# Own places for the first tiles' K and V, another order of the front, and weight pieces by columns, in an attention and feed-forward kernel

## The chip, the cores and the metric

The kernel runs on one core of a Trainium2 chip. The metric is the device time in microseconds of one execution of the program. Each core has the engines TensorE (PE in the profile), VectorE (DVE), ScalarE (ACT), GpSimd (POOL) and SyncE (SP); each runs its own list of instructions in order, and they meet at semaphores. Transfers are issued by SP and ScalarE and carried by 16 DMA engines.

## The reference

One transformer layer on x of shape (2, 4096, 512). The attention is a linear memory that learns while it reads: 16 heads of 32, and blocks of 16 tokens in order.

```python
k = rope(x @ Wk.T);  v = x @ Wv.T              # 16 heads of 32
W = eye(32)                                    # per sequence and head
for kc, vc in blocks_of_16_tokens:             # in order
    z = kc @ W
    W = W - kc.T @ (z - vc) * 2 / (16 * 32)
x1 = layernorm(x + (layernorm(zs) * ln_gamma + ln_beta) @ Wo.T)
h  = silu((x1 @ gate_w.T) * gate_s) * ((x1 @ up_w.T) * up_s)     # 1408 wide
out = layernorm(x1 + (h @ down_w.T) * down_s)
```

Everything is float32. The gate, up and down weights are drawn from -1, 0 and 1.

## The kernel before, in words

**Tiles.** A tile n is 128 tokens of both sequences (b = 0, 1); there are 32 tiles. Eight blocks of a tile make eight scan steps. For fast float32 products an operand is kept as a high and a low part; a projection of one half tile (`project`, L768) is twelve matmuls of 128x512: four chunks of the 512 inputs, and high x high, high x low, low x high in each. For the feed-forward only x is split; the weights are used as they are if the low 16 bits of all of them are zero, which the kernel finds out itself: VectorE takes a maximum over each of twelve weight pieces (`weigh`, L1089), GpSimd reduces it over partitions, and TensorE branches on the result to one of two programs (`rest`) before the first feed-forward unit.

**Ticks and slots.** The program of every engine is written as ticks t = -1 to 35 of 16 slots s. In tick t TensorE projects K and V of tile t (b = 1) and of tile t + 1 (b = 0), scans tile t - 1, does the output projection and norm of tile t - 2 and the feed-forward of tiles t - 2 and t - 3. Scan step i has slots 2i and 2i + 1: `scan_z` (L740, z = K W), then on VectorE `scan_err` (L1017, z - V), on ScalarE `save_z` (L560, writes z over the V rows), on TensorE `scan_state` (L757), and on VectorE `step_state` (L1027). Within a slot the order of the statements in each engine's `tick` is the order of its program. The front is ticks -1 to 2 up to slot 14 of tick 2 (`FFN_SLOT`), where the branch stands.

**K and V.** VectorE rotates K (`rotate`, L1004 and L1009) into `k_tok`, GpSimd adds the halves (L484), ScalarE copies V out (L589). They go through DRAM (`store_k` L345, `store_v` L341 to `k_scr`, `v_scr`) and come back as rows by scan step: eight loads of 32 KB for a half of K and eight for a half of V (`load_k_half0` and so on, L306; for tiles 0 and part of 1 ScalarE's `load_v_rows`, L627). Every tile uses the same place in `k_scr` and `v_scr`, so a store of V waits until the rows of the tile before have landed. K is also turned for the scan: by TensorE for tiles 0 to 2, else by VectorE and through `kT_scr`.

**z.** z of a tile goes to `z_scr` in three stores (`store_z` L288: steps 0 to 3, 4 to 6, 7) and comes back by token in sixteen loads (`load_z`, L297) into `z_tok`. VectorE takes its statistics (L942) and normalizes it (L956) in the tick after the scan. The turned z is split and projected with wo (`project_o`); then `add_o` (L1074) adds x, loaded by `load_x` (L395) and biased by GpSimd (`add_bias`, L513).

**Queue of SP.** One list per tick, with waits in it; what stands behind a wait is issued after it.

**Weights.** wk, wv, wo come in by SP and are split by ScalarE (L556) and VectorE (L986). The feed-forward weights are first copied in DRAM (`copy_ffn`, L646) and then loaded (`load_ffn`, L653), both issued by ScalarE between its other work, in four pieces of each of the three matrices; a piece of gate or up is 128 rows of 1408, a piece of down 384 rows of 512.

## Time and profile before

| | us |
|---|---|
| median of 3 runs (lowest to highest) | 1942.27 (1934.59 to 1945.26) |
| profiled execution, its own time | 1946.0 |
| its span, first to last instruction | 1944.2 |
| TensorE busy in the span | 1852.8 |
| VectorE, GpSimd, ScalarE busy | 1186.0, 638.4, 547.9 |

The mean granted TensorE clock was 0.983 of full speed. Busy times are sums over the span and don't say what the end waits for; the stages and waits further down do.

### The profile page before, as it was taken

The numbers are of one execution on the slowest core, as the hardware profiler recorded it, in microseconds if no ns is written. First come the engines' busy times: TensorE is split into PE (matmuls) and PEld (weight loads), VectorE is DVE, ScalarE is ACT, GpSimd is POOL, SyncE is SP. The second block draws the span as 40 slices with busy tenths as digits, with TensorE's granted clock in tenths as the row PEclk, the third lists the DMA queues.
The fourth block names the chain that finished last, engine by engine and source line by source line (L and its number), as shares of the span: only waits on it lengthen the run. The fifth ranks groups of instructions, "written<-read, shape, count | busy, mean of one in ns | idle before, by whom it ended". The sixth has DMA issues, their size and how long they took to land.

```text
span 1944.2 us, 60610 instructions
## 1 busy us (share of the span) xinstructions
PE 1852.8 (95%) x25792; PEld 1478.3 (76%) x25792; DVE 1186.0 (61%) x2612; ACT 547.9 (28%) x1236; POOL 638.4 (33%) x775
## 2 busy tenths in 40 slices
PE   6569999999999999999999999999999999999887
PEld 4348777877877777877777787777878878777676
DVE  3555666666666656666665666666666666666643
ACT  2113222232223232322223232222322232322222
POOL 1113333333333333333333333333333333333333
PEclk9779999999999999999999999999999999999999
DMA  7674554455444455545445545444554544555310
GB/s 265 201 222 134 152 151 129 140 166 165 140 147 147 141 146 162 157 144 155 127 144 161 164 143 159 148 130 141 165 167 139 151 147 137 148 153 150 93 55 23
DMA packets 302512, 287.26 MB, mean 148 GB/s; under 512 B 42784, under 2 KB 252320, under 8 KB 302112
## 3 DMA queue, kind: packets, MB, share of 16 engines
q1 hardware_dynamic: 295968, 265.26, 46.0%
q10 hardware_dynamic: 6272, 18.09, 2.7%
q8 instruction: 205, 3.36, 0.7%
q14 instruction: 67, 0.55, 0.1%
HBM read 152.65 MB, written 139.20 MB: 150 GB/s over the span
## 4 chain that ended last, share of the span: by engine, by line
PE 76%; DVE 9%; DMA 7%; SPq 4%; ACT 2%; issue 2%; ACTq 0%; POOL 0%; POOLq 0%; DVEq 0%
PE gu_acc L787 30%; PE work L768 24%; PE down_acc L799 13%; PE scan_acc L740 4%; PE scan_acc L757 3%; DVE x_tok L956 2%; SPq L306 2%; DMA z_scr<-v_rows 2%; DVE hid L1032 2%; DMA landed<-x1T_scr 2%; DVE turned L961 2%; DVE state L1027 1%; DMA landed<-zT_scr 1%; SPq L350 1%; ACT hid L571 1%
## 5 line engine op out<-in xcount | busy, mean ns | idle before, releaser
L500 POOL TENSOR_TENSOR hid_lo<-hid,hid_hi 128x256 fp32r<-128x256 f32 x352 | 263.0, 747 | 629.9 <-ACT hid_hi L581 629.8
L787 PE MATMUL gu_acc<-x_hi,gw 128*128 128x256 f32 x1372 | 375.2, 306 | 8.7 <-DVE hid L1032 3.2
L571 ACT ACTIVATE hid<-gu_acc,gate_scale 128x256 f32<-128x256 f32 x343 | 162.6, 474 | 765.6 <-PE gu_acc L787 765.4
L1032 DVE SCALAR_TENSOR_TENSOR hid<-gu_acc,up_scale,hid 128x256 f32<-128x256 f32 x343 | 165.5, 483 | 300.5 <-ACT hid L571 300.5
L787 PE MATMUL gu_acc<-x_lo,gw 128*128 128x256 f32 x1372 | 339.5, 280 | 0.0
L787 PE MATMUL gu_acc<-x_hi,uw 128*128 128x256 f32 x1372 | 338.8, 280 | 0.0
L787 PE MATMUL gu_acc<-x_lo,uw 128*128 128x256 f32 x1372 | 338.0, 279 | 0.0
L1027 DVE SCALAR_TENSOR_TENSOR state<-scan_acc,half_step,state 128x256 f32<-128x256 f32 x512 | 223.5, 478 | 170.2 <-PE scan_acc L757 164.9
L787 PEld LDWEIGHTS gu_acc<-x_hi,gw 128*128 128x128 f32 x1372 | 258.0, 188 | 44.9 <-DVE hid L1032 18.7
L799 PE MATMUL down_acc<-dw,hid_hi 128*128 128x512 f32 x704 | 282.0, 401 | 2.4 <-POOL hid_lo L500 2.2
L799 PE MATMUL down_acc<-dw,hid_lo 128*128 128x512 f32 x704 | 279.1, 396 | 0.0
L787 PEld LDWEIGHTS gu_acc<-x_lo,gw 128*128 128x128 f32 x1372 | 259.0, 189 | 0.4
L787 PEld LDWEIGHTS gu_acc<-x_hi,uw 128*128 128x128 f32 x1372 | 258.2, 188 | 0.0
L787 PEld LDWEIGHTS gu_acc<-x_lo,uw 128*128 128x128 f32 x1372 | 258.0, 188 | 0.0
L768 PE MATMUL work<-wk,fm 128*128 128x512 f32 x756 | 202.9, 417 | 11.1 <-DVE fm L1078 11.1
L768 PE MATMUL work<-wo,fm 128*128 128x512 f32 x768 | 196.6, 405 | 7.8 <-DVE x_tok L1074 4.5
L581 ACT ACTIVATE hid_hi<-hid 128x256 fp32r<-128x256 f32 x352 | 146.9, 417 | 139.7 <-DVE hid L1032 138.4
L768 PE MATMUL work<-wv,fm 128*128 128x512 f32 x696 | 180.1, 401 | 4.2 <-DVE k_sin L1009 4.2
L560 ACT ACTIVATE v_rows<-scan_acc 128x256 f32<-128x256 f32 x256 | 97.6, 381 | 292.6 <-DVE err L1017 283.2
L768 PEld LDWEIGHTS work<-wk,fm 128*128 128x128 f32 x756 | 141.4, 195 | 47.3 <-DVE fm L1078 11.5
L768 PEld LDWEIGHTS work<-wo,fm 128*128 128x128 f32 x768 | 141.0, 190 | 41.1 <-issue 5.0
L740 PEld LDWEIGHTS scan_acc<-state,k_cols 64*32 64x32 f32 x8192 | 75.9, 107 | 124.2 <-issue 97.8
(121 smaller groups left out, 2230.4 us busy)
## 6 DMA issues: line engine op xcount, KB each, us to landing
x_fm<-xT SPq DMA_DIRECT2D x64, 256.0 KB, 3.4
k_scr<-k_tok SPq DMA_DIRECT2D x32, 512.0 KB, 6.6
k_rows<-k_scr SPq DMA_DIRECT2D x512, 32.0 KB, 2.1
z_scr<-v_rows SPq DMA_DIRECT2D x32, 512.0 KB, 3.5
z_tok<-z_scr SPq DMA_DIRECT2D x512, 32.0 KB, 1.8
x_tok<-x SPq DMA_DIRECT2D x32, 512.0 KB, 5.7
out<-x_tok SPq DMA_DIRECT2D x31, 512.0 KB, 3.4
v_rows<-v_scr SPq DMA_DIRECT2D x488, 32.0 KB, 2.0
```

What stands on the lines that cost most here:

```text
L306: sp.dma_start(place[:, i0:i0 + NS // 2, :], scr[b, i0 * MB:i0 * MB + P // 2, hg * P:(hg + 1) * P] .rearrange("(i t) c -> t i c", t=MB)).t ...
L500: pool.tensor_tensor(hid_lo[m % RING][:], hid[m % 2][:], hid_hi[m % RING][:].bitcast(F32), ALU.subtract).then_inc(hid_lo_ready, 1)
L560: act.activation(v_rows[:, i].rearrange("p a (r c) -> p a r c", r=2), z_acc.rearrange("p r (a c) -> p a r c", a=2), ACT.Copy).then_inc(z_s ...
L571: act.activation(hid[m % 2][:], gu_bank(n, m)[:, 0:TOK], ACT.Silu, scale=gate_scale[:, m:m + 1]).then_inc(silu_done, 1)
L581: act.activation(hid_hi[m % RING][:], hid[m % 2][:], ACT.Copy).then_inc(hid_hi_ready, 1)
L740: mm = pe.matmul(z_acc[j * HEAD:(j + 1) * HEAD, r, odd * 2 * HEAD:(odd + 1) * 2 * HEAD], lhsT=k_cols[k, i // 2, g, i % 2, :], rhs=state[k, ...
L757: mm = pe.matmul(step_acc[q, j, :], lhsT=k_rows[k, i, q], rhs=err[k, :, h, :], start=True, stop=True, skip_group_check=True, tile_position ...
L768: mm = pe.matmul(acc[:], lhsT=fm[p_x][:, c, b, :], rhs=w[p_w][:, c, :], start=(c == 0 and k == 0), stop=(c == NC - 1 and k == 2))
L787: mm = pe.matmul(gu_bank(n, m)[:, k * TOK:(k + 1) * TOK], lhsT=w[:, c, m * P:(m + 1) * P].bitcast(dt), rhs=part[:, c].bitcast(dt), start=( ...
L799: mm = pe.matmul(down_acc[b][:], lhsT=part[m % RING][:, b * P:(b + 1) * P].bitcast(dt), rhs=dw[:, m, :].bitcast(dt), start=(m == 0 and par ...
L1027: dve.scalar_tensor_tensor(part, step_acc.rearrange("p j (o e) -> p j o e", o=2), half_step[:, e:e + 1], part, ALU.mult, ALU.add).then_inc ...
L1032: dve.scalar_tensor_tensor(hid[m % 2][:], gu_bank(n, m)[:, TOK:2 * TOK], up_scale[:, m:m + 1], hid[m % 2][:], ALU.mult, ALU.mult).then_inc ...
```

## The change

Tile 2 is projected within tick 1, beside the first scan, and tile 3 (b = 0) in tick 2, all of it ahead of the branch. K and V of tiles 1 and 2 get buffers of their own (`k_half`, `v_half`), and `k_scr`, `v_scr`, `kT_scr` a place for each tile; K is stored in two transfers; waits for reuse of the places go. Tile 2's K is turned by VectorE and through DRAM as later tiles are. SP's list is written out for ticks 0 to 2: the sixteen loads of z of tile 0 move to tick 2 behind its last store, the rows of V of tile 1 come by SP. The statistics of z of tile 0 move from slot 0 to slot 3 of tick 2. wo is scaled by ScalarE, the low part of x of tile 2 taken by GpSimd, x of tile 3 loaded by ScalarE. Pieces of gate and up become 352 columns of all 512 rows; their copies and loads and the weighings come at other slots.

```diff
-WEIGHED = {(1, 13): (0,), (1, 15): (1,), (2, 1): (2,), (2, 3): (3,), (2, 6): (4,), (2, 8): (5,), (2, 10): (6,), (2, 11): (7,),
-           (2, 12): (8,), (2, 13): (9, 10, 11)}
-EARLY_TICKS = 3
-HALF_UNITS = {1: (0, 2), 2: (2, NC)}
+WEIGHED = {(1, 5): (0,), (1, 8): (1,), (1, 12): (2,), (1, 14): (3,), (2, 0): (4,), (2, 2): (5,), (2, 5): (6,), (2, 8): (7,),
+           (2, 10): (8,), (2, 11): (9,), (2, 12): (10,), (2, 13): (11,)}
+FRONT = 3
+BY_PE = 2
+K, V = 0, 1
+HALVES = ((0, 2), (2, NC))
+FIRST_UNITS = ((K, 1, 1), (V, 1, 1), (K, 2, 0), (V, 2, 0), (K, 2, 1), (V, 2, 1))
 LAST = NT - 1
-LONE = 1
...
-        k_scr = nc.dram_tensor("k_scr", [BATCH, P, DM], F32, kind="Internal").ap()
-        v_scr = nc.dram_tensor("v_scr", [BATCH, P, DM], F32, kind="Internal").ap()
+        k_scr = nc.dram_tensor("k_scr", [NT, BATCH, P, DM], F32, kind="Internal").ap()
+        v_scr = nc.dram_tensor("v_scr", [NT, BATCH, P, DM], F32, kind="Internal").ap()
         z_scr = nc.dram_tensor("z_scr", [NS, P, 2, P], F32, kind="Internal").ap()
-        kT_scr = nc.dram_tensor("kT_scr", [HQ, HEAD, HQ, NG, HEAD], F32, kind="Internal").ap()
+        kT_scr = nc.dram_tensor("kT_scr", [NT, HQ, HEAD, HQ, NG, HEAD], F32, kind="Internal").ap()
...
-        PIECES = [(w, c, c + 1) for w in (gw, uw) for c in range(NC)] + [(dw, c, min(c + 3, NM)) for c in range(0, NM, 3)]
+        QUARTER = INTER // NC
+        PIECES = ([w[:, :, c * QUARTER:(c + 1) * QUARTER] for w in (gw, uw) for c in range(NC)]
+                  + [dw[:, c:min(c + 3, NM), :] for c in range(0, NM, 3)])
...
-        v_tok = [sb("v_tok", [P, DM]), k_sin]
+        v_tok = sb("v_tok", [P, DM])
...
-        hid = [sb(f"hid{i}", [P, TOK]) for i in range(2)]
+        hid_both = sb("hid", [P, 2, TOK])
+        hid = [hid_both[:, i, :] for i in range(2)]
...
         def v_bank(n, b):
-            return (gu_acc, down_acc[1])[b] if n == 0 else down_acc[0] if n < EARLY_TICKS else work
+            return (gu_acc, down_acc[1])[b] if n == 0 else down_acc[0] if n < FRONT else work
+
+        def k_half(n, b):
+            if n < FRONT and n % 2:
+                return v_tok[:] if b == 0 else hid_both[:].rearrange("p a t -> p (a t)")
+            return k_tok[:, b, :]
+
+        def v_half(n, b):
+            if n == 0 or n >= FRONT:
+                return (v_tok, k_sin)[b][:]
+            if n % 2:
+                return landed[:].rearrange("p h g t -> p (h g t)")[:, b * DM:(b + 1) * DM]
+            return x_tok[:, b, :]
 
         def k_by_dma(n):
-            return n >= EARLY_TICKS
+            return n >= BY_PE
 
         def kT_before(n):
-            return max(0, n - EARLY_TICKS)
+            return max(0, n - BY_PE)
...
-                    sp.wait_ge(rows_in[0], 256 * n)
-                    sp.wait_ge(rows_in[1], 256 * n)
-                sp.dma_start(v_scr[b], v_tok[b][:]).then_inc(v_stored, 16)
+                if b == 0:
+                    sp.wait_ge(v_stored, 32 * n)
+                sp.dma_start(v_scr[n, b], v_half(n, b)).then_inc(v_stored, 16)
 
             def store_k(n):
-                sp.wait_ge(k_ready, 2 * n + 2)
-                sp.dma_start(k_scr.rearrange("b t f -> t b f"), k_tok[:]).then_inc(k_stored, 16)
+                sp.wait_ge(k_stored, 32 * n)
+                for b in range(BATCH):
+                    sp.wait_ge(k_ready, 2 * n + b + 1)
+                    sp.dma_start(k_scr[n, b], k_half(n, b)).then_inc(k_stored, 16)
...
             def store_kT(n):
                 sp.wait_ge(k_turned, 2 * n + 2)
-                sp.wait_ge(kT_in, 16 * n)
-                store_turned(kT_scr, kT_stored)
+                store_turned(kT_scr[n], kT_stored)
...
             def load_x(n):
                 if n == 0:
-                    sp.wait_ge(w_low, 2 * NC)
+                    sp.wait_ge(v_stored, 32 * FRONT)
                 else:
...
             def tick(t):
-                sc, o, y = t - 1, t - 2, t - 4
-                if within(sc) and sc >= 1:
-                    load_k_half1(sc)
-                if within(sc) and sc >= 1:
-                    load_v_half1(sc)
-                if within(t):
...
-                if within(t):
-                    store_k(t)
-                    store_v(t, 1)
-                if t == 0:
-                    load_k_half0(t)
-                    load_k_half1(t)
-                if within(sc):
-                    store_z(sc, 0, NS // 2)
...
-                if within(sc):
-                    store_z(sc, NS // 2, NS - 1)
-                    load_z(sc, NS // 2, NS - 1, 32)
-                    store_z(sc, NS - 1, NS)
-                    load_z(sc, NS - 1, NS, 48)
-                if t == 1:
-                    load_x_fm(t + 2)
+                sc, o, y, n = t - 1, t - 2, t - 4, t
+                if t == -1:
...
+                elif t == 1:
+                    store_v(1, 0)
+                    store_k(1)
+                    store_v(1, 1)
+                    load_k_half0(1)
+                    store_z(0, 0, NS // 2)
+                    store_v(2, 0)
+                    load_v_half0(1, 0)
+                    load_v_half0(1, 1)
+                    store_k(2)
+                    store_v(2, 1)
+                    store_z(0, NS // 2, NS - 1)
+                    store_kT(2)
+                    store_z(0, NS - 1, NS)
+                elif t == 2:
+                    load_z(0, 0, NS, 48)
+                    load_k_half1(1)
+                    load_v_half1(1)
+                    load_x(0)
+                    load_kT(2)
+                    store_z(1, 0, NS // 2)
+                    load_k_half0(2)
+                    load_z(1, 0, NS // 2, 16)
+                    load_v_half0(2, 0)
+                    load_v_half0(2, 1)
+                    load_x_fm(4)
+                    store_z(1, NS // 2, NS - 1)
+                    load_z(1, NS // 2, NS - 1, 32)
+                    store_z(1, NS - 1, NS)
+                    load_z(1, NS - 1, NS, 48)
+                else:
...
+                pool.tensor_tensor(k_half(n, b), k_half(n, b), k_sin[:], ALU.add).then_inc(k_ready, 1)
+
+            def low_x(n, b):
+                pool.wait_ge(x_high, 2 * n + b + 1)
+                pool.tensor_tensor(fm[1][:, :, b, :], x_fm[:, :, b, :], fm[0][:, :, b, :].bitcast(F32),
+                                   ALU.subtract).then_inc(x_low, 1)
...
+            def scale_wo(c):
+                act.wait_ge(small_in, 16 * SMALL)
+                w = x1_tok[c // 2][:, c % 2, :]
+                act.activation(w, w, ACT.Copy, scale=ln_gamma[:, c:c + 1]).then_inc(wo_scaled, 1)
+
...
+            def load_x_fm(n):
+                act.wait_ge(x_low, 2 * n)
+                for b in range(BATCH):
+                    act.dma_start(x_fm[:, :, b, :],
+                                  xT[:, b, rows(n)].rearrange("(c p) t -> p c t", p=P)).then_inc(x_fm_in, 16)
+                act.wait_ge(k_mul, 6 * (n - 1))
+                act.dma_start(rot[n % 2][:], rope[rows(n), :].rearrange("t (a d) -> t a d", a=2)
+                              ).then_inc(rot_in[n % 2], 16)
...
-            def ffn_piece(i, c):
-                return (c, c + 1) if i < 2 else (3 * c, min(3 * c + 3, NM))
+            def ffn_piece(w, i, c):
+                w = w.rearrange("(c p) n -> p c n", p=P)
+                return w[:, :, c * QUARTER:(c + 1) * QUARTER] if i < 2 else w[:, 3 * c:min(3 * c + 3, NM), :]
...
-                    if within(t) and s == (9 if t == LONE else 5):
-                        copy_v(t, 1)
+                    if t == 0 and s == 5:
+                        copy_v(0, 1)
+                    if t == 1 and s == 4:
+                        copy_v(1, 1)
+                    if t == 1 and s == 8:
+                        copy_v(2, 0)
+                    if t == 1 and s == 12:
+                        copy_v(2, 1)
...
+                    if t == 1 and s == 2:
+                        high_x(2, 0)
+                    if t == 1 and s == 5:
+                        high_x(2, 1)
+                    if t == 1 and s == 8:
+                        load_x_fm(3)
...
+                    if t == 1 and s in (1, 3, 5, 7):
+                        scale_wo(s // 2)
                     if t == 1 and s in (2, 4, 6, 8):
                         act.wait_ge(wo_scaled, s // 2)
                         high_part(wo, x1_tok, s // 2 - 1)
-                    if t == 1 and s % 4 == 0:
-                        copy_ffn(1, s // 4)
-                    if t == 1 and s % 4 == 2:
-                        load_ffn(0, s // 4)
-                    if t == 1 and s == 12:
-                        load_v_rows(1, 0)
-                    if t == 2 and s in (0, 2, 4, 6):
-                        copy_ffn(2, s // 2)
-                    if t == 2 and s in (1, 3, 5, 7):
-                        load_ffn(1, s // 2)
-                    if t == 2 and s in (8, 9, 10, 11):
-                        load_ffn(2, s - 8)
+                    if t == 1 and s in (0, 3, 6, 9):
+                        load_ffn(0, s // 3)
+                    if t == 1 and s in (1, 4, 7, 10):
+                        copy_ffn(1, s // 3)
+                    if t == 1 and s in (11, 14):
+                        load_ffn(1, s // 14)
+                    if t == 1 and s in (13, 15):
+                        copy_ffn(2, s // 15)
+                    if t == 2 and s in (0, 2):
+                        load_ffn(1, 2 + s // 2)
+                    if t == 2 and s in (1, 3):
+                        copy_ffn(2, 2 + s // 2)
+                    if t == 2 and s in (4, 5, 6, 7):
+                        load_ffn(2, s - 4)
...
+                elif m == 0:
+                    pe.wait_ge(v_ready, 2 * FRONT)
...
+                    if t == 1 and s // 2 < len(FIRST_UNITS):
+                        unit(*FIRST_UNITS[s // 2], *HALVES[s % 2])
...
+                    if t == 2 and s in (9, 10):
+                        project_k(FRONT, 0, *HALVES[s - 9])
+                    if t == 2 and s in (12, 13):
+                        project_v(FRONT, 0, *HALVES[s - 12])
...
-                    if within(t + 1) and t != LONE and s in (13, 14):
-                        c = 3 if t >= EARLY_TICKS else 2
-                        project_v(t + 1, 0, *((0, c), (c, NC))[s - 13])
+                    if t >= FRONT and within(n + 1) and s in (13, 14):
+                        project_v(n + 1, 0, *((0, 3), (3, NC))[s - 13])
...
+                    if t == 1 and s == 2:
+                        rotate(1, 1)
+                    if t == 1 and s == 6:
+                        rotate(2, 0)
+                    if t == 1 and s == 10:
+                        rotate(2, 1)
+                    if t == 1 and s == 12:
+                        turn_k(2, 0)
+                        turn_k(2, 1)
+                    if t == 2 and s == 11:
+                        rotate(FRONT, 0)
...
-                    if within(o) and s == (0 if o != LAST else 3):
+                    if within(o) and s == (3 if o in (0, LAST) else 0):
                         dve.wait_ge(z_tok_in, 256 * (o + 1))
                         stats_of(0, 0, z_tok)
                         stats_of(0, 1, z_tok)
                         moments_of(0, o)
-                    if within(o) and s == (1 if o != LAST else 4):
+                    if within(o) and s == (4 if o in (0, LAST) else 1):
                         normalize(0, o, 0, z_tok, z_tok, zn_ready)
                         normalize(0, o, 1, z_tok, z_tok, zn_ready)
...
-                    if within(t) and s == (5 if t == LONE else 2):
-                        rotate(t, 1)
-                    if within(o) and s == (5 if o != LAST else 6):
+                    if t == 0 and s == 2:
+                        rotate(0, 1)
+                    if t >= FRONT and within(n) and s == 2:
+                        rotate(n, 1)
+                    if within(o) and s == (6 if o in (0, LAST) else 5):
                         low_zn(o, 1)
...
+                    if t == 2 and s == 8:
+                        low_x(FRONT, 0)
...
-                    if t == 1 and s in (1, 3, 5, 7):
-                        w = x1_tok[s // 4][:, s // 2 % 2, :]
-                        dve.tensor_scalar(w, w, ln_gamma[:, s // 2:s // 2 + 1], None, ALU.mult).then_inc(wo_scaled, 1)
                     if t == 1 and s in (9, 11, 13, 15):
                         low_part(wo, x1_tok, s // 2 - 4, 2 * NC)
```

## Rows read from the trace of the kernel before

**Rows 1.** Windows view: length; busy us (count) of PE, PEld, DVE, ACT, POOL; clock; DMA share; GB/s.
```profile
0.00:34.30 34.30, 23.18 (x88) 17.20 (x88) 12.34 (x22) 9.91 (x17) 8.34 (x13) 1.00 0.82 273
34.30:73.40 39.10, 26.89 (x573) 15.83 (x572) 20.40 (x42) 8.24 (x18) 4.17 (x7) 0.83 0.72 231
73.40:141.40 68.00, 34.93 (x543) 24.42 (x543) 37.37 (x63) 8.07 (x17) 8.44 (x11) 0.75 0.70 219
141.40:1820.00 1678.60, 1661.88 (x23575) 1330.35 (x23576) 1061.38 (x2367) 489.40 (x1112) 580.06 (x702) 1.00 0.50 148
```

**Rows 2.** Waits of TensorE from 34 to 142 us: total, times, longest.
```profile
PE scan_acc L740 <- DVE state L1027: 15.9, 8, 10.0
```

**Rows 3.** Chain of waits, 50 to 145 us: start, us, what.
```profile
54.82 11.05 DMA z_scr<-v_rows
...
79.93 5.49 DMA z_scr<-v_rows
...
95.11 5.85 DMA v_rows<-v_scr
101.42 8.86 DMA x_tok<-x
110.41 1.27 POOL x_tok L513
111.71 0.70 DVE x_tok L1074
...
141.38 0.68 PE scan_acc L740 x32
```

**Rows 4.** Timeline of tick 2: start, us, engine, line, operation, count, [idle before].
```profile
87.65 1.29 DVE L942 BATCH_NORM_STATS2 stats<-z_tok 128x6 f32<-128x512 f32 x2 [11.11 <-DMA z_tok<-z_scr]
...
90.25 1.14 DVE L956 TENSOR_SCALAR z_tok<-z_tok,moments,rstd 128x512 f32<-128x512 f32 x2
...
99.07 1.11 PE L842 MATMUL gu_acc<-eye,z_tok 128*128 128x128 f32 x4
...
105.64 3.05 PE L768 MATMUL work<-wo,fm 128*128 128x512 f32 x12
```

**Rows 5.** Timeline of ticks 0 and 1.
```profile
31.42 2.96 PE L768 MATMUL down_acc<-wv,fm 128*128 128x512 f32 x12
...
34.31 0.45 PE L740 MATMUL scan_acc<-state,k_cols 64*32 64x64 f32 x32
...
40.28 1.65 PE L768 MATMUL work<-wk,fm 128*128 128x512 f32 x3
...
63.46 1.61 DVE L1089 TENSOR_REDUCE low_half<-gw 128x1 f32<-128x1408 uint16 x1
...
69.59 3.65 SPq L306 DMA_DIRECT2D k_rows<-k_scr  x8
```

**Rows 6.** DMA view of four stretches; issues: count, KB each, median us to landing.
```profile
q10 hardware_dynamic: 128, 2.88, 61.7%
...
x_fm<-xT SPq DMA_DIRECT2D x2, 256.0 KB, 12.8
...
uw_scr<-uwT ACTq DMA_DIRECT2D x2, 704.0 KB, 5.7
...
z_scr<-v_rows SPq DMA_DIRECT2D x32, 512.0 KB, 3.5
...
z_tok<-z_scr SPq DMA_DIRECT2D x512, 32.0 KB, 1.8
```

**Rows 7.** Timeline around the first feed-forward unit.
```profile
135.09 4.53 DVE L1089 TENSOR_REDUCE low_half<-dw 128x1 f32<-128x1536 uint16 x3
...
145.32 1.56 PE L768 MATMUL work<-wv,fm 128*128 128x512 f32 x6
```

**Rows 8.** Waits of SP, 200 to 1820 us, and of TensorE, 150 to 1820 us.
```profile
SPq L297 <- DMA z_scr<-v_rows: 138.7, 72, 4.8
...
PE scan_acc L740 <- DVE state L1027: 4.8, 2, 2.5
```

329 lines of the change are left out of this document (195 added, 134 removed).

## Prediction

> **What bounds the kernel now.** I cut the span first into its stages. From 141.4 us on TensorE is busy 1661.88 of 1678.60 us, 16.7 us idle in some 29 ticks: nothing is to be had there. Before it TensorE is busy 23.18 + 26.89 + 34.93 = 85.0 of 141.4 us, so 56.4 us idle, and in the last two of these stages its granted clock is 0.83 and 0.75 [rows 1]. At 141.4 the first feed-forward unit starts; from there the engine is full, so the run ends earlier by as much as this point moves.
>
> The waits of TensorE up to there name VectorE's state update as the longest, one of them 10.0 us [rows 2]. That is only the nearest cause. The chain of waits shows what stands behind it: the store of the first half of tile 0's z (11.05 us from issue to landing), its last store (5.49), the row loads of V (5.85), the load of x (8.86), then add_bias, add_o at 111.71, and the feed-forward at 141.38 [rows 3]. The timeline joins the two: VectorE stands 11.11 us at the statistics of z, and because its program is in order, the state update of the second scan's first step stands behind it, and TensorE 10.0 us behind that [rows 2, 4]. So the front is set by transfers queued on SP, and by what VectorE has queued behind a wait.
>
> **The change, part by part**, against the profiled execution (1946.0 us, 1.8 over its span; it lies 3.7 us over the median of the three runs, 1942.27, and I take the same difference off that).
>
> *First scan (tick 1).* Twelve projection matmuls take 2.96 us at full clock, three took 1.65 at half [rows 5]. TensorE now has 72 of them there instead of 48; the 24 more (K and V of tile 2, second half, 5.9 us) leave tick 2. A step with two halves of a unit costs 2.96 us of projection and twice about 0.45 of scan [rows 5], 3.8 to 3.9 in all. The start does not move (same loads, same 16 row loads on ScalarE). The first step ends near 40.0, step 3 near 52.7, step 5 near 59; the last two go at VectorE's pace, which has two turns of K, two weighings of 1.61 [rows 5] and two of the low parts of wo there: near 70.5. Before, the scan of tile 1 started at 73.4. If the clock stays at half for two of the steps, the 24 matmuls in them take 0.3 us more each at the worst, up to 7 us; I allow 4, as the engine has less idle time around them than before.
>
> *Store of z, first half.* It now stands behind eight row loads of K (3.65 us for eight [rows 5]), which wait for step 3: issue near 56.4 instead of 54.8. Its landing is the price that the trace does not show. The bounds are 3.5 us (the median of its kind in the run) and 11.0 (beside weight pieces). What was different in the bad case: 704 KB pieces issued after it landed in 5.7, so it was not simply behind them. Copies of gw moved 2.88 MB in 128 packets, 22.5 KB each, and the x beside them needed 12.8 us [rows 6]. The z store goes out in runs of 1 KB. Cut by columns, a weight piece moves in runs of 352 x 4 = 1408 B, close to those of z, so I take 6, nearer the lower bound.
>
> The Trainium skill (DMA: Bandwidth & Descriptors, section Queues, rings and completion order) says that a DMA engine takes turns between the queues that have work, one whole packet of each at a time. The trace agrees with that as far as the small transfer lost 11.0 to 5.7. By the rule the cut pieces give SP its turns back, an estimate that lands at the 6 taken above; with the 11.0 of the row and no such effect the whole sum below would be 5 us smaller.
>
> *Order on SP.* z lands at 62.4 (60 to 67.4); eight row loads of V (as long as those of K) go out to 66.1 and have landed near 68, so the second scan need not wait for them as it did. Behind them: K of tile 2 in two issues, V, z, four of kT, the last z: nine issues of 0.46, the last near 70.3. Its landing was 5.49 with one weight load beside it [rows 3]; with 1.7 MB of SP's own ahead I take 6.7, so 77 (75 to 82). Then sixteen loads of z_tok, 7.3 us at the same price, to 84.3, and 1.8 to land [rows 6]: 86.1; before, the statistics of z began at 87.65 [rows 4]. Then sixteen row loads, 7.3 us again, and x is issued near 91.6. Before it was 101.42, since SP stood at the store of V of tile 2 until the row loads had landed [rows 3]; that store now has its own place in DRAM and goes out in tick 1. x lands 3.5 to 8.9 us later; I take 6: 97.6, and with 1.27 of add_bias, 98.9.
>
> *z itself.* From landing to normalized took 3.7 us, from the turn to the end of the first output projection 9.6 [rows 4]; six projection matmuls that lay inside (1.5) are gone. 86.1 + 3.7 + 9.6 - 1.5 = 97.9, a little ahead of x. What stands behind the wait is different: it comes at slot 3, so two scan steps are done before VectorE stops, where one was half done.
>
> So add_o, with a state update ahead of it, starts near 99.7 (95 to 107) instead of 111.7: 12 us.
>
> *From there to the feed-forward*, 29.7 us before. VectorE now has five weighings there instead of seven (3.2 us less), but the rotation of tile 3 waits for projections at half clock between scan steps. I take no change (-3.2 to +1.5). The last three weighings took 4.53 in a row [rows 7]; the pieces that they wait for are issued four slots earlier.
>
> *After it.* The second half of V of tile 3 stood behind the branch, 1.56 us [rows 7]; it is now ahead of it, in time that waits for VectorE: 1.5 us less.
>
> *Costed at nothing.* Low parts of x on POOL (cover: two slots of TensorE; without it 1.3 us each, as add_bias), ScalarE's scaling of wo and its loads of x (ScalarE is busy 8.24 of 39.1 [rows 1]), the places in DRAM, and in each later tick one more issue for K: SP stood 138.7 us for z and more for other things in that stretch, while TensorE's longest sum of waits was 4.8 [rows 8]. Uncovered, that issue would cost 0.46 x 29 = 13 us.
>
> Sum: 12 + 1.5 = 13.5 us less, 1932.5 for the profiled execution, 1929 for the median. With all bounds on the good side add_o is at 95 and 21 us are won; on the bad side 107, half clock and a longer tail leave 1 to 2. Its own range: 1921 to 1938.
>
> **Rivals.** *The gain is eaten by the backlog.* Between 38 and 60 us nine weight pieces are issued instead of seven; if the store of z again needs 11, add_o comes at 104 to 107 and the gain is 5 to 8 us: 1936. For it: the DMA share is already 0.72 in that stage [rows 1]. Against it: total bytes are the same, and long packets were what delayed SP's.
>
> *Slower: weighings stand in the scan.* The place is VectorE's slots 12 and 14 of tick 1. Each weighing waits for its piece, and the state update and the last z stand behind it. Tick 1 now issues twelve pieces (8.6 MB) and some 4.5 MB of tiles. At the 219 GB/s of the stage behind it [rows 1] 13.1 MB take 60 us instead of the 36 that I give them, if that rate is all that the shorter runs get; then the last z comes 24 us later, add_o at 123.6, and the time is 1953. It decides from the point at which pieces lag by more than 12 us; for over 0.5% it takes 23. Against it: the rate was not the limit there, as the share stood at 0.70.
>
> *A gain beyond the bounds*: stores of z at 3.5 and TensorE at full clock in the tail too, 25 us: 1917.
>
> **How the numbers follow.** 0.5%, 9.7 us, is about what a measurement of this kernel can tell from no change. The forecast gets 0.58, the greater gain 0.05, the backlog 0.24, the weighings 0.13. A forecast near its lower edge is no more than the same, the backlog near its better edge is faster; these cancel, and 0.01 of the weighings falls within: faster 0.63, same 0.25, slower 0.12. The range must hold eight in ten: it takes in the backlog, part of the greater gain and the edge of no change, 1915 to 1944.
>
> **What would show it.** Right: in the profile after, z's first store lands in 5 to 7 us; the second scan starts near 71 without a wait for rows; x is issued near 91.6; add_o near 100; the feed-forward near 129; nothing changes after. Wrong: a z store of 11 us or more (step 2), VectorE waiting for a weight piece in tick 1 (the slower rival), a wait between add_o and the feed-forward that was not there, or TensorE waits after 141 us.

## The result, and the profile after

The changed kernel takes 1935.61 us (median of 20 runs, 1930.32 to 1941.93) against 1939.26 of the kernel before (20 runs beside them, 1931.41 to 1945.26): a ratio of 0.9978 [0.9968, 0.9988], 4.3 us less (3.7 between the medians). Forecast were 13.5 us less, 1929 for the median, and faster by more than 0.5%. The sign is right and the size is a third of what was forecast.

The two profiles must be read with care: the one of before is of an execution of 1946.0 us, above all timed runs of that kernel, the one of after of the quickest of 20, 1930.32. They differ by 15.7 us, so only a small part of that is the change. A second profile of each comes with the experiments.

The windows view of after, by stage (columns as in [rows 1]):
```profile
34.30:73.40 39.10, 27.77 (x624) 18.62 (x622) 23.69 (x43) 12.00 (x24) 8.45 (x11) 0.87 0.99 331
73.40:82.00 8.60, 3.04 (x128) 1.82 (x128) 5.47 (x8) 0.77 (x2) 0.00 (x0) 0.50 1.06 382
82.00:100.00 18.00, 7.14 (x100) 5.22 (x108) 7.05 (x15) 1.85 (x4) 0.72 (x1) 0.56 0.65 208
```
The number to see is the DMA share: 0.99 in the first scan and full up to 82 us, where [rows 1] has 0.72. The engines move 331 GB/s instead of 231; then they fall to 208. The traffic has been pulled ahead, into the very stretch in which K, V and z go through DRAM.

The timeline of SP, which holds the order of the front (start, us of issue, line, operation, count):
```profile
54.85 0.43 SPq L305 DMA_DIRECT2D z_scr<-v_rows  x1
55.38 0.45 SPq L357 DMA_DIRECT2D v_scr<-x_tok  x1
63.16 4.92 SPq L323 DMA_DIRECT2D v_rows<-v_scr  x8
68.19 0.87 SPq L363 DMA_DIRECT2D k_scr<-k_tok  x2
69.11 0.45 SPq L357 DMA_DIRECT2D v_scr<-x_tok  x1
69.60 0.78 SPq L305 DMA_DIRECT2D z_scr<-v_rows  x1
70.43 3.35 SPq L368 DMA_DIRECT2D kT_scr<-turned  x4
73.82 1.65 SPq L305 DMA_DIRECT2D z_scr<-v_rows  x1
81.64 7.34 SPq L314 DMA_DIRECT2D z_tok<-z_scr  x16
89.03 3.70 SPq L323 DMA_DIRECT2D k_rows<-k_scr  x8
92.77 5.01 SPq L323 DMA_DIRECT2D v_rows<-v_scr  x8
97.83 0.43 SPq L414 DMA_DIRECT2D x_tok<-x  x1
```
The chain of waits of the same execution gives the landings, and what ended last up to the branch, as [rows 3] did:
```profile
54.85 8.24 DMA z_scr<-v_rows
...
67.67 5.97 DMA v_rows<-v_scr
73.82 7.81 DMA z_scr<-v_rows
...
97.83 5.54 DMA x_tok<-x
103.50 1.27 POOL x_tok L570
104.80 0.70 DVE x_tok L1206
105.64 5.47 PE work L884 x12
...
132.91 0.68 PE scan_acc L856 x32
133.59 3.72 PE gu_acc L903 x16
```
And VectorE's timeline shows the two places where it stands, in brackets:
```profile
73.66 0.43 DVE L1149 TENSOR_TENSOR err<-scan_acc,v_rows 128x256 f32<-128x256 f32 x1 [5.00 <-DMA v_rows<-v_scr]
...
90.45 1.29 DVE L1064 BATCH_NORM_STATS2 stats<-z_tok 128x6 f32<-128x512 f32 x2 [10.40 <-DMA z_tok<-z_scr]
```
Read together: the second scan waits for V's rows (5.00 us), where the kernel before stood 2.33 us, with the rows of K the last to come; the last z lands at 81.64; only then SP issues sixteen loads of z (7.34 us) and sixteen row loads, and x goes out behind all of these. The statistics of z begin later than before (90.45 against 87.65 [rows 4]), although add_o comes earlier (104.80 against 111.71 [rows 3]). The stall of VectorE ahead of these statistics is where it was and nearly as long (10.40 us, before 11.11).

### The profile page after: what moved, and what is told of

The parts are those of the page before. It is cut to its first block, busy times and chain, and to the rows that moved or that the text cites. A ratio compares the mean times of both kernels' runs of the same rounds, so it can differ in the third digit from the quotient of the medians.

```text
span 1928.5 us, 60665 instructions
## 1 busy us (share of the span) xinstructions
PE 1845.4 (96%) x25784; PEld 1476.2 (77%) x25784; DVE 1190.9 (62%) x2608; ACT 549.8 (29%) x1238; POOL 644.6 (33%) x777
## 4 chain that ended last, share of the span: by engine, by line
PE 84%; DVE 8%; DMA 3%; SPq 2%; ACT 1%; issue 1%; ACTq 0%; POOL 0%; POOLq 0%; DVEq 0%
PE gu_acc L903 33%; PE work L884 26%; PE down_acc L917 15%; PE scan_acc L856 4%; PE scan_acc L873 4%; DVE x_tok L1078 2%; DVE hid L1164 2%; DVE state L1159 1%; DVE turned L1083 1%; SPq L323 1%; ACT hid L650 1%; DMA landed<-x1T_scr 1%; DMA z_scr<-v_rows 1%; PE scan_acc L903 1%; PE down_acc L884 1%
## 5 line engine op out<-in xcount | busy, mean ns | idle before, releaser
L884 PE MATMUL work<-wk,fm 128*128 128x512 f32 x756 | 197.3, 409 | 11.4 <-DVE fm L1210 11.4
L884 PEld LDWEIGHTS work<-wo,fm 128*128 128x128 f32 x768 | 141.4, 191 | 39.7 <-issue 7.0
```

The costliest lines, as they stand in the source:

```text
L884: mm = pe.matmul(acc[:], lhsT=fm[p_x][:, c, b, :], rhs=w[p_w][:, c, :], start=(c == 0 and k == 0), stop=(c == NC - 1 and k == 2))
```

## The experiments

Sixteen more runs were made, two of them repeats (before_again, after_again). Each line gives, from its one profile, the start of the statistics of z, the issue of x, the first add_o and the first scan matmul behind the branch (us), and the ratio to the kernel before of runs on the same chip. The same kernel's branch moves by 2.7 to 4.0 us from one execution to another (fourth and fifth row, first and second), so single times tell only larger differences; the ratios rest on 5 to 20 runs.

| kernel | statistics | x | add_o | branch | ratio [95%] |
|---|---|---|---|---|---|
| before, first profile | 87.65 | 101.42 | 111.71 | 141.38 | |
| before_again | 86.20 | 99.72 | 108.63 | 137.37 | 0.9998 [0.9986, 1.0011] |
| before_cols | 84.61 | 98.16 | 106.95 | 134.42 | 0.9974 [0.9965, 0.9983] |
| changed, first profile | 90.45 | 97.83 | 104.80 | 132.91 | 0.9978 [0.9968, 0.9988] |
| after_again | 92.30 | 99.45 | 107.34 | 135.61 | 0.9975 [0.996, 0.999] |
| after_rows | 95.81 | 103.50 | 110.95 | 137.33 | 1.0000 [0.9991, 1.001] |
| after_warm | 90.40 | 97.76 | 105.41 | 133.49 | 0.997 [0.996, 0.998] |
| after_unweighed | 94.16 | 102.39 | 111.99 | 136.67 | 0.9972 [0.9961, 0.9983] |
| after_paced | 89.06 | 95.77 | 104.75 | 134.32 | 0.9982 [0.997, 0.9993] |
| after_nocopy | 88.73 | 95.86 | 102.92 | 130.95 | 0.9943 [0.9929, 0.9956] |
| after_kT | 89.43 | 97.06 | 104.84 | 132.34 | 0.9955 [0.994, 0.997] |
| after_x | 89.09 | 87.75 | 102.41 | 129.32 | 0.9959 [0.9943, 0.9974] |
| after_order | 90.91 | 84.65 | 103.76 | 129.31 | 0.9937 [0.9923, 0.9951] |
| after_order_warm | 89.95 | 84.88 | 103.28 | 131.37 | 0.9955 [0.9939, 0.997] |
| after_order_paced | 88.48 | 82.22 | 100.81 | 129.59 | 0.9945 [0.9932, 0.9959] |
| after_order_late | 91.89 | 84.22 | 104.87 | 130.44 | 0.9943 [0.9927, 0.9958] |
| after_order2 | 89.18 | 84.18 | 101.94 | 127.49 | 0.9942 [0.9923, 0.996] |
| after_order2_mid | 85.08 | 80.02 | 98.00 | 123.63 | 0.9933 [0.9915, 0.9951] |

**Which part gives the gain: column pieces or the rebuilt front?** after_rows is the changed kernel with the old cut of the gate and up pieces, before_cols the kernel before with the new one alone; after_again is the changed kernel once more.
```diff
-        PIECES = ([w[:, :, c * QUARTER:(c + 1) * QUARTER] for w in (gw, uw) for c in range(NC)]
+        PIECES = ([w[:, c:c + 1, :] for w in (gw, uw) for c in range(NC)]
...
-                return w[:, :, c * QUARTER:(c + 1) * QUARTER] if i < 2 else w[:, 3 * c:min(3 * c + 3, NM), :]
+                return w[:, c:c + 1, :] if i < 2 else w[:, 3 * c:min(3 * c + 3, NM), :]
```


> The changed kernel once more, for a second profile and times on the same chip as the next three. All theories: 3 to 6 us faster than before. If the difference between the profiles (15.7 us) was mostly luck in the later ticks, the feed-forward again starts near 133 us and the later ticks of 56.97 us carry another few us of waits for transfers.

> The changed kernel with its gate and up pieces as rows again (128 rows of 1408), all else as changed. Theory packets (long packets of the weights delay SP's stores): the first store of z of tile 0 lands in 11 us or more instead of 8.2, the second scan starts 3 us or more later, and the run is 3 to 6 us slower than the changed kernel. Rival order (what counts is the order on SP, the pieces' shape does nothing): the store lands in 7 to 9 us and the time is that of the changed kernel within 1 us.

> The kernel before with the column pieces alone. Theory packets: its first store of z lands in 6 to 8 us instead of 11.0 and the run is 3 to 5 us faster than before. Rival order: no change within 1 us; slightly slower if shorter runs cost the DMA engines more.

Four corners: neither 1, columns alone 0.9974, rebuilt front alone 1.0000, both 0.9978 and 0.9975. The whole gain is that of the cut; the rebuilt front adds nothing that can be measured. The likely mechanism shows in the landing of the first half of z: the DMA view of after_rows between 34.3 and 82 us,
```profile
q10 hardware_dynamic: 3938, 10.76, 63.6%
...
z_scr<-v_rows SPq DMA_DIRECT2D x1, 512.0 KB, 12.6
```
the same of the changed kernel,
```profile
q10 hardware_dynamic: 8911, 11.25, 68.5%
q1 hardware_dynamic: 5606, 4.89, 30.5%
...
z_scr<-v_rows SPq DMA_DIRECT2D x1, 512.0 KB, 8.2
v_scr<-x_tok SPq DMA_DIRECT2D x2, 256.0 KB, 8.3
```
and of the kernel before in its second profile:
```profile
q10 hardware_dynamic: 2526, 7.78, 51.5%
q1 hardware_dynamic: 5002, 3.53, 24.2%
...
z_scr<-v_rows SPq DMA_DIRECT2D x1, 512.0 KB, 8.6
```
(q10 is ScalarE's queue, q1 that of SP: packets, MB, share; one execution each.) With the same schedule, 10.76 MB in 3938 packets leave z 12.6 us, 11.25 MB in 8911 packets 8.2. In the kernel before, where less is in flight, it goes from 8.6 (11.05 in [rows 3]) to 7.0. By the rule of the Trainium skill that the prediction cited, a DMA engine changes queues only behind a whole packet (DMA: Bandwidth & Descriptors, section Queues, rings and completion order); the order of these four numbers agrees with it. The q10 rows also show what the rebuilt front did with this: from 34.3 to 82 us ScalarE's queue has moved 11.25 MB instead of 7.78.

**Half clock behind the branch, and VectorE's weighings.** after_warm puts 18 matmuls ahead of TensorE's wait for the branch; after_unweighed leaves out the weighing of the last five pieces.
```diff
+            for _ in range(18):
+                pe.matmul(down_acc[0][:], lhsT=wk[0][:, 0, 0:P], rhs=wk[0][:, 0, :], start=True, stop=True)
```
```diff
+                if piece >= 7:
+                    dve.memset(low_half[:, piece:piece + 1], 0.0).then_inc(low_half_max, 1)
+                    return
```


> The changed kernel with 18 unneeded projection matmuls (wk against itself into a bank that is free) on TensorE ahead of its wait for the branch, 4.7 us of work in a wait of 5. Theory clock (the first feed-forward units ran at the lower clock because TensorE stood idle 5 us before): granted clock 1.0 from the branch on, tick 3 starts 2.5 to 3 us earlier after the branch, the run 2 to 3 us faster than the changed kernel. Rival (the clock falls all the same, or the units wait for something else): no change, or up to 0.5 us slower where the matmuls outlast the wait.

> The changed kernel without the weighing of the last five weight pieces: the maxima over the low halves of pieces 7 to 11 are set to zero in their place, with no wait for the piece. Theory that VectorE's weighings between add_o and the branch set the start of the feed-forward: five weighings of some 1.6 us are gone, so the branch comes 5 to 8 us earlier after add_o (20 to 23 us in place of 28.1) and the time falls by 5 to 8 us. Rival: the layer norm, the turns and the low parts with TensorE at half clock set it; then the stretch stays above 26 us and the time within 2 us.

In the changed kernel TensorE idles 5.15 us ahead of the branch, and its first sixteen gate and up matmuls take 3.72 us in place of 2.08: the granted clock is 0.50 there, 1.2 GHz. With the extra matmuls the clock stays at 1.00 and the sixteen take 2.08; the ratio goes from 0.9978 to 0.997, inside the intervals. The same matmuls in the reordered kernel (below) gave 0.9955 where it had 0.9937. So the half clock is real and its worth too small to be told here. Without five weighings the stretch from add_o to the branch is 24.7 us where the changed kernel has 28.1, between the 20 to 23 of the theory and the 26 of the rival, and the time did not move by its interval. The chain of the changed kernel ends in VectorE's last maximum, with GpSimd's reduction right behind it:
```profile
131.18 0.18 DVE low_half L1330
...
131.49 0.39 POOL low_most L619
```
In after_unweighed that reduction comes late:
```profile
131.41 0.18 DVE low_half L1333
131.58 3.66 issue
135.25 0.39 POOL low_most L619
```
So VectorE's queue does set the branch in the changed kernel. Without the weighings GpSimd does: 3.66 us pass after VectorE's result is there, and the reduction starts 6.11 us after GpSimd's own last instruction (the K of tile 3). The profile shows nothing that it waits for; two MODIFY_POOL_CONFIG of the same source line stand at 129.1. What passes in between no run shows. With the reduction at once behind VectorE, as in the changed kernel, the stretch would be some 21 us (an estimate), which is what the theory had. In the changed kernel GpSimd's pause is 6.97 us, so only some 0.9 us of the weighings can be won before GpSimd is in the way.

**The traffic pulled ahead.** after_paced issues and weighs the pieces at the slots of the kernel before; after_nocopy leaves out the copies of the up and down weights and reads these pieces from the copied gate weights, so that the up and down weights are left out of the computation.
```diff
-                    if t == 1 and s in (0, 3, 6, 9):
-                        load_ffn(0, s // 3)
...
-                    if t == 2 and s in (4, 5, 6, 7):
-                        load_ffn(2, s - 4)
+                    if t == 1 and s % 4 == 0:
+                        copy_ffn(1, s // 4)
+                    if t == 1 and s % 4 == 2:
+                        load_ffn(0, s // 4)
+                    if t == 2 and s in (0, 2, 4, 6):
+                        copy_ffn(2, s // 2)
+                    if t == 2 and s in (1, 3, 5, 7):
+                        load_ffn(1, s // 2)
+                    if t == 2 and s in (8, 9, 10, 11):
+                        load_ffn(2, s - 8)
```
```diff
             def copy_ffn(i, c):
+                if i > 0:
+                    return
...
-                src = (gw_scr, uw_scr, dw_scr)[i]
-                act.wait_ge(ffn_copied[i][c], 16)
+                src = gw_scr if i < 2 else gw_scr.rearrange("d n -> (d n)").rearrange("(n d) -> n d", d=DM)
+                for k in range(NC):
+                    act.wait_ge(ffn_copied[0][k], 16)
```


> The changed kernel with ScalarE's issues of the weight pieces, and the weighings, at the slots that they had in the kernel before; all else as changed, the column pieces too. Theory (bandwidth): in the changed kernel the DMA engines were at 0.99 of their time from 34 to 73 us and moved 331 GB/s, against 0.72 and 231 before, because the pieces were issued up to 30 us earlier; K, V and z of SP stood in that. With the old slots the share falls under 0.9, V lands in 4 to 6 us in place of 8, the second scan waits under 2 us for its rows, the statistics of z begin at 80 to 85 in place of 90.45. What the end gains is less sure, since pieces and weighings then come later: branch 126 to 133. Rival (order on SP): the share falls but the statistics stay above 88.

> The changed kernel without the copies of up and down weights between places in DRAM: these pieces are read from the copied gate weights, so the up and down weights are left out of the computation; every load and its time of issue stay. It takes 5.8 MB of copies out of the stretch from 34 to 85 us. Theory (bandwidth): the same order on SP, with DMA share near 0.7 there, brings V in 4 to 5 us, z in 3.5 to 5, the statistics of z at 78 to 83 (90.45 changed), add_o at 92 to 97, the branch at 120 to 126 and a time 8 to 12 us under the changed kernel's: then the prediction's steps were right but for the traffic of the pieces issued ahead. Rival (order on SP and VectorE's list): statistics stay above 87 and the time within 3 us.

Both theories hold a part. Without the copies VectorE's wait for V's rows at the second scan is gone (none, 5.00 in the changed kernel), the DMA share from 34 to 73 us is 0.75 instead of 0.99, and the time falls by 0.35% (0.9978 to 0.9943), some 7 us: so much are the copies of 5.8 MB worth when they are gone altogether; the change only moved them. But the statistics came only 1.7 us earlier, to 88.73, where 78 to 83 was expected. SP's timeline of that kernel says why:
```profile
73.84 0.71 SPq L305 DMA_DIRECT2D z_scr<-v_rows  x1
80.02 7.33 SPq L314 DMA_DIRECT2D z_tok<-z_scr  x16
87.39 3.70 SPq L323 DMA_DIRECT2D k_rows<-k_scr  x8
```
The last z still goes out at 73.84, behind 4.35 us of issues of turned K, and the sixteen loads still stand behind its landing. That is the order on SP, and no free DMA engine shortens it. Old slots for the pieces (after_paced) brought the share to 0.90, the V wait to 2.16, the statistics to 89.06, as the rival had it, and no time at all (0.9982). The stretch from add_o to the branch grew from 28.1 to 29.6, with seven weighings in it again in place of five; none of them waits for its piece.

**The order on SP.** after_order has the last two stores of z and the first eight loads of z ahead of turned K, and x ahead of the row loads; after_order_warm adds the 18 matmuls.
```diff
                     store_z(0, NS // 2, NS - 1)
-                    store_kT(2)
                     store_z(0, NS - 1, NS)
+                    load_z(0, 0, NS // 2, 16)
+                    store_kT(2)
                 elif t == 2:
-                    load_z(0, 0, NS, 48)
+                    load_z(0, NS // 2, NS, 48)
+                    load_x(0)
                     load_k_half1(1)
                     load_v_half1(1)
-                    load_x(0)
```
after_kT and after_x are the two halves of it that can stand alone, one edit each in the changed kernel:
```diff
-                    store_kT(2)
...
                     load_x(0)
+                    store_kT(2)
```
```diff
                     load_z(0, 0, NS, 48)
+                    load_x(0)
                     load_k_half1(1)
                     load_v_half1(1)
-                    load_x(0)
```
after_order2 has turned K behind x as well:
```diff
                     store_z(0, NS // 2, NS - 1)
-                    store_kT(2)
                     store_z(0, NS - 1, NS)
+                    load_z(0, 0, NS // 2, 16)
                 elif t == 2:
-                    load_z(0, 0, NS, 48)
+                    load_z(0, NS // 2, NS, 48)
+                    load_x(0)
+                    store_kT(2)
                     load_k_half1(1)
                     load_v_half1(1)
-                    load_x(0)
```


> The changed kernel with another order on SP alone: in tick 1 the last two stores of z and the load of its first half stand ahead of the stores of turned K of tile 2, and in tick 2 x stands ahead of the sixteen row loads of the second half. Theory: the rebuilt front lost its gain in SP's list. In the changed kernel the last z was issued at 73.82, the 16 loads of z cost 7.34 us behind it, the statistics of z began at 90.45 and x was issued at 97.83. Moving the four stores of kT behind (3.35) and half of the z loads ahead (3.7) brings the statistics to 82 to 85, x issued near 86, add_o at 93 to 98 in place of 104.80, the branch to the feed-forward 6 to 10 us earlier, and the time 6 to 10 us under the changed kernel's (near 1925). Rival 1: the DMA engines are the limit there, not SP's order; then the landings lengthen by what the issues gain, and the time stays within 2 us of the changed kernel's. Rival 2: VectorE's tail (weighings, rotation) sets the branch: add_o comes early, the branch does not, and the stretch from add_o to the branch grows from 28.1 us.

> The kernel with SP's list reordered, and 18 matmuls of no use to the result (written to a bank that the next start overwrites) ahead of TensorE's wait for the branch to the feed-forward. Theory: half clock at the first feed-forward units, seen in the changed kernel (gate_up matmuls of 3.72 in place of 2.08 until 142), costs 2 to 3 us that a busy engine does not pay: 1 to 3 us less than the reordered kernel, near 1923. Rival: what is gained at the first units is lost elsewhere, as the first such trial moved the time by no more than its interval: no difference.

> The changed kernel with the four stores of turned K moved from ahead of the last z to behind x, and nothing else moved. Theory: the last z is issued 3.4 us earlier (70.4 in place of 73.82) and lands 4 to 6 us earlier; the 16 loads, the statistics, x and add_o move with it: statistics at 85 to 87, add_o 4 to 5 us earlier, ratio 0.995 to 0.996. Rival: the landing of the last z is set by the weight pieces and not by what is ahead of it on its own queue: then it lands at 80 or later all the same, and the ratio stays 0.9978.

> The changed kernel with the load of x ahead of the sixteen row loads of the second half, and nothing else moved: x is issued near 89 in place of 97.83 and lands by 95. Theory (x is the last to arrive at add_o): add_o follows what is late next, the chain from z, which in the changed kernel ended near 101 to 103: 3 us earlier, and the second half of the output projection runs at full clock (2.3 us less): ratio 0.995 to 0.996. Rival: the row loads that now come 0.5 us later, and z's chain, hold the end; ratio 0.9978.

> The reordered kernel with the four stores of turned K of tile 2 behind x as well, so that nothing but z stands between the last z and its loads. In the reordered kernel the last 8 loads of z were issued by 84.6 but landed near 90.6, 6 us later, with the 512 KB of turned K issued just ahead of them on the same queue; in the changed kernel, with rows alone behind, they landed 1.4 us after the last issue. Theory (the queue of SP is served in order, and turned K ahead of z is what z waits for): the statistics of z begin at 80 to 85 in place of 90.9, add_o at 95 to 100 in place of 103.8, the branch 3 to 6 us earlier, ratio 0.991 to 0.9925. Rival (the weight pieces on the other queue hold it up, whatever the order): statistics at 88 or later, ratio as that of the reordered kernel, 0.9937.

x alone: issued at 87.75 in place of 97.83, add_o 2.4 us earlier, ratio 0.9959. Turned K alone: 0.9955. The intervals of both reach into that of the changed kernel, so neither half is shown by itself. In the profile of turned K the last z went out 3 us earlier and landed at 80.7 all the same, as the rival had it: what is ahead of it on SP was not what held it, and the statistics moved by 1.0 only. All together 0.9937 and 0.9942, both clear of the changed kernel's interval. The theory that the order is what was lost holds for the time (7 to 8 us by the ratios), but its step on the statistics failed twice: 90.91 and 89.18, where 82 to 85 and 80 to 85 were expected. In after_order the second half of the z loads was issued 4 us earlier than in the changed kernel, and took longer to land (the DMA share is 1.07 to 1.08 from 74 to 92 us), which is the first rival's mechanism, though not its time; that execution had V's rows 1.3 us later too.

**Order and traffic together.** after_order_paced is the first order with all pieces at the old slots, after_order_late the first order with only the four copies of dw moved, to slot 3 of tick 2.
```diff
-                    if t == 1 and s in (13, 15):
-                        copy_ffn(2, s // 15)
...
-                    if t == 2 and s in (1, 3):
-                        copy_ffn(2, 2 + s // 2)
+                    if t == 2 and s == 3:
+                        for c in range(NC):
+                            copy_ffn(2, c)
```
after_order2_mid is the second order, with the pieces of tick 1 at the old slots, the copies of dw in slots 0 to 3 of tick 2, and the weighings between the two schedules.
```diff
+                    if t == 1 and s % 4 == 0:
+                        copy_ffn(1, s // 4)
+                    if t == 1 and s % 4 == 2:
+                        load_ffn(0, s // 4)
+                    if t == 2 and s in (0, 1, 2, 3):
+                        load_ffn(1, s)
+                        copy_ffn(2, s)
                     if t == 2 and s in (4, 5, 6, 7):
                         load_ffn(2, s - 4)
```


> The kernel with SP's list reordered (last stores of z ahead of turned K, half of the z loads early, x ahead of the second half's rows) and the weight pieces at the slots of the kernel before. Reordering alone gave 0.9937 of the time before: x came early, but the statistics of z stayed at 90.9, as the z loads issued 7 us earlier took 5.8 us to land in place of 2.1. Theory (bandwidth): with both, the statistics come at 77 to 82 and add_o at 92 to 97. Branch at 122 to 128 unless pieces or weighings are now the last to end; ratio 0.990 to 0.993. Rival: the late pieces of dw set the branch, at 132 or later; ratio 0.995 or more.

> The reordered kernel with the four copies of the down weights moved behind the third step of tick 2, into the stretch in which the DMA engines of the changed kernel moved only 65 to 93 GB/s (81 to 95 us); all other pieces as in the changed kernel. It takes 2.9 MB out of the stretch from 61 to 79. Theory (bandwidth): the statistics of z begin 4 to 7 us earlier than 90.9, add_o follows by 3 to 6, branch at 122 to 126, ratio 0.990 to 0.992. Rival: the copies now stand beside the loads of z and x and delay them as much: no gain over 0.9937.

> The second reordered kernel with the weight pieces of tick 1 at the slots of the kernel before, so that the three loads of up pieces and two copies of down pieces that the changed kernel issues before 80 us come later, and the pieces behind them as in the changed kernel; weighings in between. Theory (bandwidth of the pieces still costs something): statistics another 2 to 4 us earlier than those of the second reordered kernel, branch 1 to 3 us earlier, ratio 0.989 to 0.991. Rival: pieces no longer matter, and later weighings lengthen the stretch from add_o to the branch by 2 to 3 us, as with all pieces at the old slots: ratio 0.993 or more.

The first two gave nothing over the order alone (0.9945 and 0.9943 against 0.9937). At the old slots the stretch from add_o to the branch is 28.8 us instead of 25.6, again with seven weighings in it. The stretch that after_order_late wanted to use is quiet in the changed kernel only from 85 to 95 us (a DMA share of 0.23 to 0.57), and in the reordered kernel it is full; the statistics stayed at 91.89. The third has the lowest median, 1923.93 us (6 runs, 1923.09 to 1925.74) against 1938.79 of before, 0.9933 [0.9915, 0.9951]; the expectation of 0.989 to 0.991 was still too good, and the interval of this kernel holds the ratios of both reordered kernels. SP's timeline of it, and VectorE's two waits:
```profile
61.54 5.33 SPq L323 DMA_DIRECT2D v_rows<-v_scr  x8
...
68.46 1.53 SPq L305 DMA_DIRECT2D z_scr<-v_rows  x2
70.04 9.94 SPq L314 DMA_DIRECT2D z_tok<-z_scr  x16
80.02 0.43 SPq L414 DMA_DIRECT2D x_tok<-x  x1
```
```profile
70.71 0.42 DVE L1145 TENSOR_TENSOR err<-scan_acc,v_rows 128x256 f32<-128x256 f32 x1 [0.15 <-DMA v_rows<-v_scr]
...
85.08 1.29 DVE L1060 BATCH_NORM_STATS2 stats<-z_tok 128x6 f32<-128x512 f32 x2 [8.29 <-DMA z_tok<-z_scr]
```
```profile
34.30:73.40 39.10, 29.19 (x674) 19.43 (x680) 23.67 (x45) 12.37 (x25) 8.87 (x12) 0.88 0.89 275
...
82.00:100.00 18.00, 9.44 (x121) 6.70 (x122) 12.54 (x20) 1.85 (x4) 3.35 (x3) 0.64 1.07 377
```
This is the front that the prediction described, with another order on SP: second scan near 71 without a wait to speak of, statistics at 85.08 (forecast 86.1), add_o at 98.00 (99.7), branch 13.7 us ahead of before's second profile, and 13 us less by the ratio, where 13.5 were forecast. The share is 0.89 in the scan, and the stretch behind it is used (1.07). In this one execution it took both, z loads and x ahead of what can wait, and pieces of tick 1 no earlier than they were. By the times only the order is shown: 0.9933 against 0.9942 and 0.9937 is within the intervals.

## Why the prediction was wrong

1. **Right.** Tick 1's projections run at full clock (1.00 from 34.3 to 60 us; six matmuls take 1.66 at both ends), and it ends before 71: VectorE is through with it at 68.6. Moving 24 matmuls into it put nothing off, as the rows of V came later still.
2. **Right in direction.** Column pieces shorten the landing of the first half of z. It took 8.24, not 6 (bounds 3.5 to 11.0): 2.2 us too good, less the 1.5 that the issue was earlier.
3. **The step that failed: Order on SP.** Each term was priced with rows of a stage at a DMA share of 0.72. Eight row loads of V took 4.92 to issue, not 3.65; they landed at 73.64, not 68, so the second scan waited 5.00 us where none was forecast (before, it was 2.33, and K's rows came last, not V's); four stores of turned K took 3.35, not 1.84. The last z went out at 73.82 (forecast 70.3) and took 7.81 (6.7): landed at 81.64, not 77. The 7.34 of the sixteen loads was as forecast. It stands in the sum, but the prediction does not name it as a price of the change: the kernel before has two loads behind its last z (from 84.00, 0.77 us in its second profile) in place of sixteen, so 2.4 us were won on the landing, 6.6 paid on the loads, and the statistics came 4.2 later. Then V's rows again, 5.01 for 3.65: x at 97.83, not 91.6, and add_o at 104.80, not 99.7. Another order of the same issues won 7 to 8 us (after_order, after_order2).
4. **The backlog was named, and waved off.** That rival had add_o at 104 to 107 and 1936 us; it came to 104.80 and 1935.61. The match is in part luck: its condition, a store of z of 11 us, did not come (8.24), its gain was 5 to 8 us from a median 3.0 higher, and the measured one is 4.3. What held was the lag of the transfers behind that store. Against the rival the prediction set that "total bytes are the same". They are, but not by then: up pieces were loaded from 57.67 instead of 75.98, and down copies began at 60.96 instead of 75.34 (before's second profile). Without these copies 7 us are gained (after_nocopy); with the pieces back at their old slots nothing is (after_paced), so what their earlier place alone costs stays open.
5. **From add_o to the branch** 28.1, not 29.7: within the bounds given, and set by VectorE's weighings, as the prediction reckoned, with GpSimd ready only some 0.9 us earlier (an estimate, from after_unweighed).
6. **The V of tile 3**, forecast at 1.5 less. From the branch to the first scan step of tick 3 it took 10.2 us (132.91 to 143.06) instead of 8.8 (141.38 to 150.15), as the half clock lasted some 9 us behind the branch (to 142) instead of 3.6 (141.4 to 145.0): 1.4 lost where 1.5 was to be won. With the clock kept up (after_warm) it took 7.6 us, 1.1 less than before. The clock of this stretch was in no term of the sum.
7. **The base.** The sum was made against an execution whose front was longer than the kernel's usual one: branch at 141.38, in the second profile 137.37 (before_again was expected within 3 us of the first, or 4 and more earlier if its front was the cause; add_o came 3.1 earlier and the branch 4.0). The forecast scaled its time (3.7 us over the median), but left the 12 us at add_o whole; part of them was that execution's z of 11.05 us, 8.56 in the second. Of the 13.5 us, 5.1 were lost ahead of add_o (3), 2.9 behind the branch (6) and 4.0 were never there (7), and 1.6 were won between (5): 3.1 are left, and 4.3 were measured. This goes by the first profile of the changed kernel; in its second one the branch is 2.7 later.

That 1935.61 lies within the stated range, 1915 to 1944, is no merit: the time before, 1939.26, lies within it too.

By their first profiles the start of tick 3's output projection moved from 170.71 to 163.61; by the second ones from 166.44 to 166.34, though the second spans still differ by 4.8 us (1936.2 and 1931.4). Some of the gain may lie in later ticks: over the 28 ticks behind these points, the excess over 56.97 us a tick sums to 7.6, 5.9 and 3.6 us in the three profiles with the front of before, to 0.9 to 4.4 in the fifteen with the rebuilt one. No run tells whether that is the places in DRAM, the two stores of K or chance, and after_rows (1.5 us there, ratio 1.0000) speaks against it. That stays open.

## What to carry to other kernels

When a change moves transfers ahead, add up the bytes of each stretch by all queues before pricing any landing: landings from a stage at a DMA share of 0.72 do not hold at 0.99 (here 7.81 us for the last z, before 5.49 and 6.00). On an in-order queue, count what stands between the last producer and the first consumer, in both kernels: sixteen short loads behind the last store cost more than the store gained. When work is taken out to see whether an engine sets the pace, look at what releases the end then: without its weighings VectorE was ready, and GpSimd was not. And make the sum against a second profile of the same kernel where one can be had: of one execution's landing of 11.05 us, 2.5 were not there in the next.

## What the runs showed of the hardware

The price of issuing a transfer varies, and the DMA share beside it does not tell it. Eight row loads took 3.79 us at a share of 1.02 (changed kernel, K's at 100.61), 4.92 at 1.07 (the same, V's at 63.16) and 4.94 at 0.59 (after_nocopy, V's at 62.32); four stores of turned K took 1.97 at 1.14 (after_order2, behind x) and 4.35 at 1.03 (after_nocopy, between two stores of z). What makes the difference stays open.

The granted clock stayed at 0.50 for some 9 us behind an idle time of 5.15 us in the changed kernel, and for 3.6 us behind one of 7.53 in the kernel before, so the idle time alone does not tell how long the half clock lasts. In the first TensorE stood for VectorE once more within the 9 us (0.64 us ahead of 138.38), in the second it ran through.

GpSimd's reduction over partitions began 6.11 us after GpSimd's last instruction when nothing else held it (after_unweighed), and took 0.38 itself.
